# A context copy moved from ScalarE to GpSimd, row gathers and additions regrouped, and two loads moved, in an eight-layer kernel

### Which function is being tuned?

```python
x = x + tanh(g_ffn[0]) * moe(layernorm(x))          # 32 experts, top 8
q, k, v = x_ @ Wq.T + bq, ctx @ Wk.T + bk, ctx @ Wv.T + bv   # 16 heads of 16
s = clip(q @ k.T / 4, -50, 50)
s = clip(where(mask > 0.5, s, -10000), -50, 50)
delta = softmax(s) @ v @ Wo.T + bo
x = x + tanh(g_xattn[1]) * layernorm(clip(rs, 0, 0.3) * delta)
```

### What was edited?

- The copy of a tile's context columns (cT) goes from ScalarE to GpSimd, behind the inverse square root of the turn.
- The gathers are regrouped: none in turn 0, 8 in each of turns 1 to 5, then 7 in each, and all of a turn's gathers come before zed.
- VectorE's 8 additions of a tile are no longer together behind the division: two follow each of the four clips.
- The mask is loaded at the start of the attention stage and no longer in the expert stage.
- The weights of layer 2's attention are loaded in the attention stage, as soon as the last addition is done, and no longer in the stage behind it.

```diff
--- before.py
+++ after.py
@@ -934,7 +934,6 @@
                 sp.dma_start(xg[j % XR][:], dx[j * P:(j + 1) * P, :]).then_inc(xg_in[j % XR], 16)
 
             sp.dma_start(starts[:], D["c_starts0"].unsqueeze(0)).then_inc(const_in, 16)
-            sp.dma_start(rows.mask_i[:], D["mask_T"]).then_inc(rows.mask_in, 16)
             for n in range(B):
                 lanes.load(sp, n)
             sp.wait_ge(scattered, 16 * TOPK * SB)
@@ -1165,20 +1164,16 @@
         self.y_out = [ph.sem(f"y_out{i}") for i in range(3)]
         self.slot_i, self.weight = ph.sb("slot_i", [P, SB, TOPK], I32), ph.sb("weight", [P, SB, TOPK])
         self.yk_in, self.added = [ph.sem(f"yk_in{i}") for i in range(GR)], ph.sem("rows_added")
-        self.mask_i, self.mask_in = ph.sb("mask_i", [P, B], I32), ph.sem("mask_in")
-        self.parts = {}
-        at = 0
-        for t in range(B):
-            for part, n in enumerate((0, 5) if t == 0 else (4, 3)):
-                self.parts[t, part] = range(min(at, SB * TOPK), min(at + n, SB * TOPK))
-                at += n
-
-    def gather(self, pool, t, part):
+        self.upto = [0]
+        for t in range(1, B):
+            self.upto.append(min(self.upto[-1] + (8 if t < 6 else 7), SB * TOPK))
+
+    def gather(self, pool, t):
         TOPK, GR, NT = L0["TOPK"], L0["RING"], L0["NT"]
-        for n in self.parts[t, part]:
-            if n == 0:
-                for r, sem in enumerate(self.y_out):
-                    pool.wait_ge(sem, 16 * len(range(r, NT, len(self.y))))
+        if t == 1:
+            for r, sem in enumerate(self.y_out):
+                pool.wait_ge(sem, 16 * len(range(r, NT, len(self.y))))
+        for n in range(self.upto[t - 1] if t else 0, self.upto[t]):
             b, k = n // TOPK, n % TOPK
             if b >= GR and k == 0:
                 pool.wait_ge(self.added, TOPK * (b - GR + 1))
@@ -1302,10 +1297,11 @@
         stats, mv, rstd = ph.sb("stats", [P, 6]), ph.sb("mv", [P, 2]), ph.sb("rstd", [P, 1])
         bq, bo, gam, bet = (ph.sb(n, [P, C]) for n in ("bq", "bo", "gam", "bet"))
         rs = ph.sb("rs", [P, 1])
+        mask_i = ph.sb("mask_i", [P, B], I32)
         upper = ph.sb("upper", [P, B])
-        (consts, cT_ready, qkv_ps, v_ready, sc_ps, clipped, exp_done, pv_done, oT_ready, back_ps, den_steps,
+        (mask_in, consts, cT_ready, qkv_ps, v_ready, sc_ps, clipped, exp_done, pv_done, oT_ready, back_ps, den_steps,
          att_ready, attT_ps, attT_ready, out_ps, delta_ready, stats1, stats2, rstd2, zed_ready, tail_pool) = (
-            ph.sem(n) for n in ("consts", "cT_ready", "qkv_ps", "v_ready", "sc_ps", "clipped", "exp_done",
+            ph.sem(n) for n in ("mask_in", "consts", "cT_ready", "qkv_ps", "v_ready", "sc_ps", "clipped", "exp_done",
                                 "pv_done", "oT_ready", "back_ps", "den_steps", "att_ready", "attT_ps", "attT_ready", "out_ps", "delta_ready",
                                 "stats1", "stats2", "rstd2", "zed_ready", "tail_pool"))
         v_clear = ph.sem("v_clear")
@@ -1318,8 +1314,11 @@
 
         @block.sync
         def _(sp):
+            sp.dma_start(mask_i[:], D["mask_T"]).then_inc(mask_in, 16)
             G["load"](sp, "l2f")
             G["load"](sp, "l3")
+            sp.wait_ge(back.added, L0["TOPK"] * SB)
+            G["load"](sp, "l2")
 
         @block.gpsimd
         def _(pool):
@@ -1333,6 +1332,9 @@
             def stats(b, p):
                 if not (isinstance(b, int) and b == 0):
                     nm.pool(pool, b, p)
+                if not (isinstance(b, int) and b < 2):
+                    hold(pool, qkv_ps, b - 1, G["spare"])
+                pool.tensor_copy(cT[p][:], G["ctxT"][:, :, bass.ds(b * P, P)]).then_inc(cT_ready, 1)
                 if isinstance(b, int) and b == 0:
                     tq.clear_rows(pool)
                     clear_values()
@@ -1355,10 +1357,11 @@
                 x = G["x_all"][:, b, :]
                 pool.tensor_tensor(x, zed[p][:], x, ALU.add).then_inc(tail_pool, 1)
 
-            pool_order = (("out", 4), ("stats", 0), ("rows0", 0), ("zed", 4), ("rows1", 0))
-            pipeline(pool, pool_order, {"stats": stats, "out": out, "zed": tail,
-                                        "rows0": lambda t, p: back.gather(pool, t, 0),
-                                        "rows1": lambda t, p: back.gather(pool, t, 1)}, peel=B,
+            def rows_of(t, p):
+                back.gather(pool, t)
+
+            pool_order = first_half[:3] + (("rows_of", 0),) + first_half[3:]
+            pipeline(pool, pool_order, {"stats": stats, "out": out, "zed": tail, "rows_of": rows_of}, peel=B,
                      extra={B: [lambda: nx.pool(pool, 0, 0)]})
 
         @block.tensor
@@ -1457,11 +1460,7 @@
                 if not (isinstance(b, int) and b == 0):
                     nm.scalar(act, b, p)
 
-            def context(b, p):
-                after(act, qkv_ps, b - 1)
-                act.activation(cT[p][:], G["ctxT"][:, :, bass.ds(b * P, P)], ACT.Copy).then_inc(cT_ready, 1)
-
-            steps = {"xT": xT, "stats": context, "turn": lambda b, p: tq.scalar(act, b, p),
+            steps = {"xT": xT, "turn": lambda b, p: tq.scalar(act, b, p),
                      "spread": lambda b, p: tq.scalar_rest(act, b, p), "attT": turn_out, "oT": o_turned}
             for s in range(4):
                 steps[f"S{s}"] = lambda b, p, s=s: exp(b, p, s)
@@ -1471,10 +1470,10 @@
         def _(dve):
             def constants():
                 dve.wait_ge(*G["loaded"]["l1"])
-                dve.wait_ge(back.mask_in, 16)
+                dve.wait_ge(mask_in, 16)
                 ch = Chain(dve, consts, 6)
                 ch.turn(0)
-                ch(dve.tensor_copy(upper[:], back.mask_i[:]))
+                ch(dve.tensor_copy(upper[:], mask_i[:]))
                 ch(dve.tensor_scalar(upper[:], upper[:], 0.5, 100.0, ALU.is_gt, ALU.mult))
                 ch(dve.tensor_scalar(upper[:], upper[:], -50.0, None, ALU.add))
                 ch(dve.tensor_scalar(rs[:], W["L1_xattn_residual_scale"][:, 0, :], 0.0, 0.3, ALU.max, ALU.min))
@@ -1560,8 +1559,8 @@
                     steps[f"w{j}{part}"] = lambda b, p, j=j, part=part: quantise(b, j, part)
                 steps[f"back{part}"] = lambda b, p, part=part: add_rows(b, part)
             dve_order = [x for name, lag in order for x in (
-                [(name, lag)] + ([(f"w{j}{name[1]}", 1 + j) for j in range(2)] if name[0] == "S" else [])
-                + ([(f"back{part}", ND - 1) for part in range(4)] if name == "divide" else []))]
+                [(name, lag)] + ([(f"back{name[1]}", ND - 1)] + [(f"w{j}{name[1]}", 1 + j) for j in range(2)]
+                                 if name[0] == "S" else []))]
             pipeline(dve, dve_order, steps, peel=B,
                      extra={B: [lambda: nx.first_stats(dve, (tail_pool, 3), (nm.xn_ready, B))],
                             B + 1: [lambda: nx.first_rows(dve, (nm.xT_ps, B))],
@@ -1794,7 +1793,6 @@
         def _(sp):
             sp.dma_start(causal[:].bitcast(U16), D["c_causal"]).then_inc(const_in, 16)
             sp.dma_start(count[:], D["c_count"].partition_broadcast(P)).then_inc(const_in, 16)
-            G["load"](sp, "l2")
 
         @block.gpsimd
         def _(pool):
```

### What does the profiler show before the change?

How to read it: one execution, slowest core, us unless ns; L and a number is a source line. 1 busy time by engine, 2 the same in 40 slices (tenths; PEclk the granted TensorE clock), 3 DMA queues, 4 the chain that set the end, 5 groups by cost and what they waited for, 6 DMA issues and landing times. The chain is left out here.

```text
span 2375.3 us, 38367 instructions
## 1 busy us (share of the span) xinstructions
PE 2102.5 (89%) x10240; PEld 1342.8 (57%) x10301; DVE 1509.3 (64%) x3649; ACT 1130.5 (48%) x3597; POOL 870.6 (37%) x1075
## 2 busy tenths in 40 slices
PE   6978998996888588879999999999998689869999
PEld 3445667874545344445556666666665355546675
DVE  6975533444898477655577777777776588842244
ACT  2021224443455255546555656556565488832342
POOL 5716630004685322323344444444443212213104
PEclk9968999998999799989999999999999799979999
DMA  6922336554221200000000000000000000201243
GB/s 228 296 79 99 115 112 183 163 163 166 63 70 39 109 1 0 0 27 1 1 1 1 0 0 0 0 0 0 0 0 1 4 7 6 110 3 54 68 133 98
DMA packets 97737, 142.44 MB, mean 60 GB/s; under 512 B 13938, under 2 KB 85363, under 8 KB 96371
## 3 DMA queue, kind: packets, MB, share of 16 engines
q1 hardware_dynamic: 85330, 107.43, 14.5%
q0 software_dynamic: 12288, 33.57, 4.4%
HBM read 100.32 MB, written 57.28 MB: 66 GB/s over the span
## 5 line engine op out<-in xcount | busy, mean ns | idle before, releaser
L2584 ACT ACTIVATE l2x_prob<-l2x_pS,l2x_nb,l2x_rms_q 128x256 f32<-128x256 f32 x256 | 142.5, 565 | 147.4 <-DVE l2x_nb L2832 147.4
L151 POOL TENSOR_TENSOR pre_rstd<-pre_mv,eps 128x1 f32<-128x1 f32 x64 | 13.6, 212 | 531.8 <-DVE pre_mv L146 531.7
L1272 PE MATMUL l2x_pQ<-big,pre_xT 128*128 128x512 f32 x312 | 149.9, 603 | 6.9 <-DVE l2x_part L2810 4.3
L1071 ACT ACTIVATE moe_act_g<-moe_pG 128x96 f32<-128x96 f32 (+1 forms) x159 | 47.6, 300 | 211.9 <-PE moe_pG L1012 100.0
L3354 DVE TENSOR_TENSOR l3f_hid<-l3f_act_g,l3f_pA 128x256 f32<-128x256 f32 (+1 forms) x103 | 38.1, 370 | 159.5 <-ACT l3f_act_g L3265 117.5
L2383 PE MATMUL l2x_pOT<-l2x_probT,l2x_v 128*128 128x512 f32 x256 | 126.4, 616 | 12.4 <-ACT l2x_probT L2599 12.4
L2373 PE MATMUL l2x_pS<-l2x_kT,l2x_qT 128*128 128x256 f32 x512 | 129.7, 383 | 0.0
L3178 PE MATMUL l3f_pA<-big,l3f_xnT 128*128 128x512 f32 x256 | 124.2, 608 | 0.0
L2390 PE MATMUL l2x_pT<-big,l2x_oT 128*128 128x256 f32 x512 | 123.8, 379 | 0.0
L3265 ACT ACTIVATE l3f_act_g<-l3f_pA 128x256 f32<-128x256 f32 (+1 forms) x103 | 35.4, 344 | 180.6 <-PE l3f_pA L3178 176.3
L2829 DVE TENSOR_REDUCE l2x_negmax<-l2x_pS 128x2 f32<-128x512 f32 x128 | 87.4, 683 | 52.6 <-PE l2x_pS L2373 50.9
(11 more groups left out here) (552 smaller groups left out, 5812.8 us busy)
## 6 DMA issues: line engine op xcount, KB each, us to landing
route_x<-in_c_zero SPq DMA_DIRECT2D x1, 16256.0 KB, 93.3
moe_xg<-route_x SPq DMA_DIRECT2D x127, 128.0 KB, 2.2
route_y<-rows_y SPq DMA_DIRECT2D x127, 128.0 KB, 1.7
big<-in_e_gu SPq DMA_DIRECT2D x1, 6144.0 KB, 17.4
l3f_xg<-route_x SPq DMA_DIRECT2D x39, 128.0 KB, 2.2
route_y<-l3f_y SPq DMA_DIRECT2D x39, 128.0 KB, 1.7
big<-in_f_gu SPq DMA_DIRECT2D x1, 4096.0 KB, 12.2
big<-in_e_down SPq DMA_DIRECT2D x1, 3072.0 KB, 24.8
```

The lines of the kernel that those rows point to most:

```text
L1272: last = pe.matmul(out, lhsT=xT[:, k, :], rhs=w[:, k, cols], start=(k == 0), stop=(k == KC - 1))
L2584: ins = act.activation(prob[g % 2][:, h, :], pS[j][:, (h % 2) * 2 * P:(h % 2 + 1) * 2 * P], ACT.Exp, scale=rms_q[g][:, h:h + 1], bias=nb[: ...
```

### How fast was the old version?

| what | value |
|---|---|
| time, median of 3 runs | 2375.51 us (2374.34 to 2377.02) |
| profiled execution's own time | 2377.02 us |
| its span | 2375.3 us |
| PE busy | 2102.5 us (89%) |
| DVE (VectorE) busy | 1509.3 us (64%) |
| ACT (ScalarE) busy | 1130.5 us (48%) |
| POOL (GpSimd) busy | 870.6 us (37%) |

### What did the forecast say?

The prediction took GpSimd, the engine with least room, to bound the attention turns; 5.5 + 2.5 + 1.5 + 1 - 1 = 9.5 us slower gave 2385 us, between 2378 and 2391 us, with slower at 0.80.

### Did it help?

The kernel now needs 1.5% more time.

The changed kernel takes 2413.30 us (median of 4, 2408.38 to 2413.71) against 2376.27 us (median of 4, 2374.34 to 2379.87) for the kernel before: 1.0149 times, 95% interval 1.0132 to 1.0168, or 37 us more. The profiled execution took 2408.4 us, and its span is 2406.6 us.

The account below looks back on a forecast made before the run.

Parts of the forecast that it names:

- GpSimd has the least room, so its added work sets the new turn: Layer 1 attention: GpSimd, idle only 0.26 us of a 13.18 us iteration, is the fullest engine and gets more work.
- The copy costs 0.5 to 0.6 us in each of ten turns, 5.5 us: Attention turns 4 to 13: context copy costs GpSimd some 0.75 us, less 0.26 us idle; 5.5 us in all.
- The eighth gather in turns 4 and 5 costs 2.5 us: Attention turns 4 and 5: each gets an eighth gather on GpSimd at 1.25 us, 2.5 us in all.
- The first additions wait for late gathers, 1.5 us: Last tiles' first addition, now right after a turn's first clip, meets gathers issued late the turn before: 1.5 us.
- The mask costs 1 us: Attention start, 559.2 us: mask load issued where VectorE used to start on it; 1 us of its 2.9 us counted.
- GpSimd can fall behind by 1 us before VectorE waits, minus 1 us: Attention stage: GpSimd may lag by about 1 us before VectorE waits for it, taking 1 us off the sum.
- The early load of the weights costs nothing: Layer 2 weights, loaded early in the attention stage: the load was off the path and stays off it; nothing.
- The way to the other side: Attention turns: VectorE sets 13.18 us; spread additions shrink, turns fall towards 12.17 us, kernel takes 2366 us; faster given 0.07.

### Why was the prediction wrong?

The forecast was slower by 9.5 us, at 2385 us (2378 to 2391); the kernel got slower by 37 us. The direction was right; the size and the mechanism behind it were not. That the direction was right is largely luck: with the gathers in two rows and the additions together, and the copy, the eighth gathers and the moved loads still in, the kernel took 2375.1 us, as before. Of the priced terms only the wait of the first additions could make it slower by itself, and in the changed kernel that wait doesn't show.

**Main cause.** The change puts all seven or eight gathers of a turn in one unbroken row on GpSimd, where there were four, the three operations of zed, and three. From about the third or fourth gather of such a row until 1 to 2 us behind its last, TensorE's semaphore signals arrive late: 4.3 us in the turn looked at and up to 5.4 us in the changed kernel, where the rows of four had made a few 1.8 us late (once 2.1 us). VectorE and ScalarE wait for these signals, and the turn grew from 13.2 to about 16.7 us over ten turns, which is 35 us. Joining the gathers alone, in the kernel before, took it from 2376.8 to 2409.8 us (ratio 1.0131, 1.0109 to 1.0153). A memset of 0.54 us behind the fourth gather, in the changed kernel, took it from 2413.3 to 2385.9 us. What carries the delay inside the chip isn't shown: with a quarter of the bytes in each gather it was smaller and the time unsteady.

Step by step:

- *GpSimd has the least room, so its added work sets the new turn; that all gathers of a turn now stand in one row has no term in the sum.* This step failed. The rows of before did show GpSimd idle for only 0.26 us of 13.18, but after the change it idles about 3.1 us a turn waiting for VectorE. The prediction added up durations on an engine; the loss is in signals between engines, which no busy time shows, and the unbroken row, put at nothing, costs 33 us by itself. Where the row is broken and the additions stand together the step holds: GpSimd then waits for nobody and sets a turn of 13.37 us against 13.18. The kernel before showed the first sign: ScalarE, free since 672.36 us, copied the transposed attention at 672.88, though TensorE's row had ended at 671.41, just beside a row of four gathers.
- *The copy costs 0.5 to 0.6 us in each of ten turns, 5.5 us.* Mis-sized. It takes 0.39 us on GpSimd, not the 0.75 us taken from a two-operand operation, and with zed between the gathers and the additions together, the copy still on GpSimd, the kernel took 2375.1 us against 2375.9 us. The turns with seven gathers last 0.19 us longer in it, which is all that the copy can cost there, 2 us over ten turns and not 5.5, and in the time of the whole kernel it doesn't show.
- *The eighth gather in turns 4 and 5 costs 2.5 us.* About right as a local size (those turns last 14.9 and 14.6 us in that same kernel, against 13.6 and 13.2 before, 2.7 us more), but given back: its turn 4 starts 4.5 us earlier (607.6 against 612.1 us). That this is so because turn 0 has no gathers isn't shown apart.
- *The first additions wait for late gathers, 1.5 us.* The mechanism was right and priced about ten times too small. With zed alone put back between the gathers, VectorE waited 18.3 us for the last gathers of a tile; with the additions put back behind the division too, the time fell from 2392.0 to 2375.1 us. In the changed kernel itself this wait doesn't show, since the late signals hold VectorE first.
- *The mask costs 1 us.* At most 0.4 us: it landed in 1.5 us, and the conversion behind it took 0.69 us where it had taken 1.84 us.
- *GpSimd can fall behind by 1 us before VectorE waits, minus 1 us.* No run measured this apart, and no row had shown it.
- *The early load of the weights costs nothing.* Right as far as seen: what follows the attention stage takes 1562 us against 1566, and 1562 to 1566 us in all kernels, with the load moved or not.
- *The way to the other side, VectorE's additions shrinking when spread.* They did shrink, from 0.65 us each to 0.51 us, and VectorE's busy time in a turn fell from 12.21 to 10.74 us; it gained nothing, since VectorE then waited. The spreading wasn't needed for it: put together again, with zed still behind all gathers, they took 0.49 us each in the one execution profiled.

One consequence adds to the loss. TensorE sits idle 2.4 us in the turn looked at for the late signals (26.5 us over ten turns), and the granted clock, 1.00 in these turns before, is 0.90 over the ten turns: it drops from 2.4 to 1.2 GHz for a part of eight of them. In the last 3.4 us of the turn looked at it is 0.56:

```profile
692.20:695.60 3.40, 3.40 (x9) 2.72 (x10) 3.19 (x8) 1.08 (x2) 0.30 (x1) 0.56 0.00 0
```

The product with the output weights, in that stretch, takes 1.70 us where it took 1.13.

### What carries over to other kernels?

Be wary of long rows of gathers on GpSimd while other engines wait for TensorE: joining rows of four and three into rows of seven cost 33 us here; rows of five and six weren't measured. Put GpSimd's other work, or a pause of half a microsecond, between them, and compare when a TensorE row ends with when its reader starts. When an engine looks full, check by the signals whether it is what the others wait for, before adding up what more work on it will cost. An addition of gathered rows that is moved earlier in a turn has to be priced by the issue time of the last gather it needs, not by VectorE's own time.

### What did the runs show of the hardware?

- TensorE's signals are 0.01 to 0.05 us behind its rows in turns without gathers, and up to 5.3 us behind them beside a row of seven indirect gathers 1.25 us apart, while VectorE's and ScalarE's stay within 0.01 us. They come in a burst behind the row: four within 0.18 us. A gap of 0.8 us between the fourth and fifth gather, where 0.3 us is usual, brought back 27 of 37 us.
- The cost isn't fixed. One and the same kernel, with seven gathers in a row and the additions together, took 2377 us in one execution and 2405 to 2415 us in four others.
- A gathered tile that VectorE was waiting for was used 2.8 us after the issue of its last gather. A 128x256 copy took 0.39 us on GpSimd, as on ScalarE (0.40 us), and a 128x256 product of two operands 0.73 us on GpSimd. The Trainium skill, Perfetto Trace Analysis, section "GPSIMD Engine Instruction", holds GpSimd's reported spans for unreliable and advises start-to-start spacing; here a gather's row reads 0.95 us and the spacing is 1.25 us, so a row of seven has to be counted at 1.25 us a gather.
